# A fusion kernel: weights read into shifted layouts inside the main block, FFN loads on two queues, image squares summed on VectorE

### What does this kernel compute?

```
xs = concat([x] + [x shifted by one pixel in each of 4 directions])   # 15 channels
t  = 16x16 patches of xs, flattened                                  # KP = 3840 values
tn = (t - mean(t)) * rsqrt(var(t) + eps) * gamma + beta
h  = concat([tn @ W + b, txt])                                       # 324 tokens x 192
h  = h + attention(layernorm(h))                                     # 12 heads, a sink
...
y  = gelu(fc1[s]^T y[s] + b1[s]);  y = fc2[s]^T y + b2[s]            # 64 experts s
```

### What was edited?

1. Preparation. The two blocks ahead of the main block are gone. Each engine starts the main block with a `prepare()`. W is read from HBM in the five shifted layouts straight into buffers that the main loop uses later; gamma and beta are read as taps in the same layout. ScalarE scales the first layout, VectorE adds the four others times their taps, TensorE sums the rows for the mean, and VectorE adds that, times the count, to `window_w`. Only semaphores order this work. Loads are issued by SyncE and ScalarE.
2. Squares. TensorE no longer weights and sums the squares (`square_strips`, 18 instructions a batch, and ScalarE's copy of its result). ScalarE squares with the root of the weight as scale, in 5 instructions, and VectorE sums the 9 columns with one strided reduction; `square_sums` stays. The embedding matmuls all move to the first 12 heads.
3. FFN. ScalarE issues the loads of fc2, SyncE those of fc1.

```diff
-EMBED_AT = [0, 5, 1, 0, 2, 0, 0, 0, 1, 0, 0, 4,
-            1, 1, 1, 1, 1, 0, 0, 0, 0, 0, 0, 0]
+EMBED_AT = [0, 5, 1, 1, 2, 1, 1, 1, 1, 1, 1, 3,
+            0, 0, 0, 0, 0, 0, 0, 0, 0, 0, 0, 0]
...
+                def load_shift(engine, n):
+                    src = W.rearrange("(r q s c) d -> s c r q d", r=PATCH, s=5, c=C)[n]
+                    lo, hi, dr = {3: (0, PATCH - 1, 1), 4: (1, PATCH, -1)}.get(n, (0, PATCH, 0))
+                    for copy, k, q0, nq in ((0, EDGE[n], 0, WIN2 - EDGE[n]), (1, 0, WIN2 - EDGE[n], PATCH - WIN2 + EDGE[n])):
+                        rows = spread[n][copy:2 * ROWS:2]
+                        for c in range(C):
+                            engine.dma_start(rows[C * lo + c:C * (hi - 1) + c + 1:C, k:k + nq], src[c, lo + dr:hi + dr, q0:q0 + nq]
+                                             ).then_inc(w_in[n], 16)
...
                 @block.sync
...
+                    def prepare():
+                        sp.wait_ge(cleared, 1)
+                        load_shift(sp, 0)
+                        sp.wait_ge(pool_cleared, 1)
+                        load_taps(sp, gains, gamma, gains_in)
+                        for n in (1, 2):
+                            sp.wait_ge(cleared, n + 1)
+                            load_shift(sp, n)
+                        sp.wait_ge(image_cleared, 1)
...
                 @block.tensor
...
-                            if front and h in (5, 6):
-                                square_strips(b + 2, range(4) if h == 5 else range(4, WIN2))
...
                 @block.scalar
...
+                    def prepare():
...
+                        load_taps(act, offsets, beta, offsets_in)
+                        for n in (3, 4):
+                            act.wait_ge(pool_cleared, n - 1)
+                            load_shift(act, n)
...
+                        act.wait_ge(first_read, 1)
+                        act.wait_ge(gains_in, 16 * TAP_PIECES)
+                        for q in range(WIN2):
+                            last = fn(spread[0][:, q], spread[0][:, q], ACT.Copy, scale=tap(gains, 0, q))
+                        last.then_inc(first_scaled, 1)
...
-                        if front:
-                            strips_mm.wait(act, b + 2)
-                            squares_mm.wait(act, b + 1)
-                            fn(strips[:], ps[:, BK4, 0:PATCHES], ACT.Copy).then_inc(strips_ready.sem, 1)
...
-                            fn(xsq[:], xp[:], ACT.Square).then_inc(sq_ready.sem, 1)
+                            for q0, q1 in ((0, 1), (1, 2), (2, 7), (7, 8), (8, 9)):
+                                last = fn(xsq[:, q0:q1], xp[:, q0:q1], ACT.Square, scale=root[:, q0:q0 + 1])
+                            last.then_inc(sq_ready.sem, 1)
...
                 @block.vector
...
+                        for n in range(1, 5):
+                            dve.wait_ge(w_in[n], 16 * W_PIECES[n])
+                            dve.drain()
+                            for q in range(WIN2):
+                                added = dve.scalar_tensor_tensor(out=window_w[:, q, 0:D], in0=spread[n][:, q], scalar=tap(gains, n, q),
+                                                                 in1=window_w[:, q, 0:D], op0=ALU.mult, op1=ALU.add)
...
+                        if front:
+                            sq_ready.wait(dve, b + 2)
+                            squares_mm.wait(dve, b + 1)
+                            dve.tensor_reduce(sq_sum[:], xsq[:].rearrange("p q n -> p n q"), AX.X, ALU.add
+                                ).then_inc(sq_summed.sem, 1)
                         if att:
                             mt_mm.wait(dve, b, 2)
                             max_in[1].wait(dve, b - 1)
...
             @block.scalar
             def _(act):
+                def load_down(n):
+                    p = n % PAIRS
+                    for j in range(2):
+                        act.dma_start(w2[2 * p + j][:], fc2[2 * n + j].rearrange("(p c) d -> p c d", c=FC)).then_inc(w2_in[p], 16)
+
+                for n in range(PAIRS):
+                    load_down(n)
                 for n in range(NPAIR):
+                    if 0 <= n - 3 and n + 1 < NPAIR:
+                        act.wait_ge(down_mm, n - 2)
+                        load_down(n + 1)
                     act.wait_ge(up_mm, n + 1)
```

More of the change, by code:

```diff
@@ L389, in early_fusion_kernel @@
                 max_in = [Signal(f"max_in{g}", 16) for g in range(2)]
-                embed_mm, strips_mm, squares_mm, xt_mm, v_mm, yt_mm, proj_mm = (
-                    Signal(n, 1) for n in ("embed_mm", "strips_mm", "squares_mm", "xt_mm", "v_mm", "yt_mm", "proj_mm"))
+                embed_mm, squares_mm, xt_mm, v_mm, yt_mm, proj_mm = (
+                    Signal(n, 1) for n in ("embed_mm", "squares_mm", "xt_mm", "v_mm", "yt_mm", "proj_mm"))
                 zt_mm, l_mm, lt_mm, ct_mm, d_mm, ym_mm = (
@@ new lines, in sems @@
+                def sems(*names):
+                    return (work.enter_context(nc.semaphore(n)) for n in names)
+                prepared, pool_prepared, image_cleared = sems("prepared", "pool_prepared", "image_cleared")
+                cleared, pool_cleared = sems("cleared", "pool_cleared")
+                attn_in, slot_in, const_in, mult_in, gains_in, offsets_in = sems(
+                    "attn_in", "slot_in", "const_in", "mult_in", "gains_in", "offsets_in")
+                w_in = list(sems(*(f"w_in{n}" for n in range(5))))
@@ new lines, in load_shift @@
+                def load_shift(engine, n):
[6 more added lines that the diff above has]
+                                             ).then_inc(w_in[n], 16)
+                        if n >= 3:
+                            at, r = (C * PATCH, 0) if n == 3 else (C * PATCH + C, PATCH - 1)
+                            engine.dma_start(rows[at:at + C, k:k + nq], src[:, r, q0:q0 + nq]).then_inc(w_in[n], 16)
@@ new lines, in early_fusion_kernel, with load_taps @@
+                W_PIECES = [6, 6, 6, 8, 8]
+                def load_taps(engine, dst, src, signal):
+                    n = TAPS - 2 * LEAD - 2
+                    for copy, j, first in ((0, 2 * LEAD, 0), (1, 0, 7 * LEAD)):
+                        for v, (lo, hi, dr) in enumerate(((0, PATCH, 0), (0, PATCH - 1, 1), (1, PATCH, -1))):
+                            engine.dma_start(dst[copy:2 * ROWS:2][C * lo:C * hi, v, j:j + n],
+                                             bass.AP(src.tensor, src.offset + RUN * (lo + dr) + first, [[RUN, hi - lo], [1, C], [1, n]])
+                                             ).then_inc(signal, 16)
+                        for v, at, r in ((1, C * PATCH, 0), (2, C * PATCH + C, PATCH - 1)):
+                            engine.dma_start(dst[copy:2 * ROWS:2][at:at + C, v, j:j + n],
+                                             bass.AP(src.tensor, src.offset + RUN * r + first, [[1, C], [1, n]])
+                                             ).then_inc(signal, 16)
@@ L470, in run, with tap @@
+                TAP_PIECES = 10
+                def tap(t, n, q):
+                    j = LEAD * (q - EDGE[n] + 2) + C * n
+                    return t[:, MOVED[n], j:j + 1]
                 def run(step, engine):
@@ L509, in stack, with place_rows @@
                                     sp.dma_start(dst, part[p][:, side, e, :]).then_inc(stack_in.sem, 16)
+                    def prepare():
[7 more added lines that the diff above has]
+                        sp.wait_ge(image_cleared, 1)
+                    def place_rows():
+                        sp.wait_ge(prepared, 1)
+                        sp.wait_ge(pool_prepared, 1)
+                        sp.wait_ge(bias_rows, 1)
+                        sp.dma_start(wqk[HALF:HALF + 1, 0], brow).then_inc(placed, 16)
+                        sp.dma_start(wv[HALF:HALF + 1, 0], bvrow).then_inc(placed, 16)
+                        for i in range(2):
+                            sp.dma_start(kst[i][SINK_ROW:MAX_ROW, :, 0:1], sink_p[:],
+                                         allow_slow_non_contiguous=True).then_inc(placed, 16)
                     def step(b, i):
@@ L513, in step @@
                             load_image(b + 3)
+                        if b == -2:
+                            place_rows()
                         if has(b):
@@ L567, in embed @@
                             mm.then_inc(embed_mm.sem, 1)
[L569 to L583 removed]
                     def square_sums(b):
[L587 removed]
+                        sq_summed.wait(pe, b)
                         for half in range(2):
                             col = 2 * (D + 1) + half
[L590 to L591 removed]
+                            mm = pe.matmul(ps[0:TILE, BK7, col:col + 1], sq_sum[:, TILE * half:TILE * (half + 1)],
+                                           ones[:], start=True, stop=True)
                         mm.then_inc(squares_mm.sem, 1)
@@ L675, in maxima @@
                         mm.then_inc(mt_mm.sem, 1)
+                    def prepare():
```

(142 more changed lines are left out.)

324 lines of the change are left out of this document (83 added, 241 removed).

### What does the profiler show before the change?

The page is one execution under the profiler, slowest core; times in us unless marked ns, Lnnn a source line. Parts: engine busy times, 40 slices in busy tenths (PEclk is TensorE's granted clock), DMA queues, the critical chain, the costliest instruction groups (busy, mean ns, idle before and its releaser), DMA issues. The chain is left out here.

```text
span 3152.2 us, 71273 instructions
## 1 busy us (share of the span) xinstructions
PE 2757.7 (87%) x24706; PEld 1983.3 (63%) x24706; DVE 1720.3 (55%) x7720; ACT 1599.8 (51%) x3234; POOL 1067.5 (34%) x1877
## 2 busy tenths in 40 slices
PE   3069999999999999999999999999999997577856
PEld 3057777777777777777777777777777775344432
DVE  2436666666666666666666666666666664111123
ACT  0036666666666666666666666666666654100000
POOL 2134444444444444444444444444444441000000
PEclk8579999999999999999999999999999997688888
DMA  3333333333333333333333333333333321899979
GB/s 104 49 92 89 92 95 94 91 93 92 91 91 93 96 96 94 97 93 97 95 94 93 95 94 93 94 92 94 91 91 91 92 76 36 206 270 271 255 210 308
DMA packets 368820, 361.12 MB, mean 115 GB/s; under 512 B 32479, under 2 KB 339756, under 8 KB 368205
## 3 DMA queue, kind: packets, MB, share of 16 engines
q1 hardware_dynamic: 344332, 339.13, 39.9%
q10 hardware_dynamic: 24128, 17.42, 1.8%
HBM read 196.51 MB, written 43.25 MB: 76 GB/s over the span
## 5 line engine op out<-in xcount | busy, mean ns | idle before, releaser
L961 DVE CUSTOM_DVE_ANT_0 ps<-ps,late 128x325 f32<-128x325 f32 (+2 forms) x2304 | 748.4, 396 | 7.6 <-PE ps L606 4.0
L813 ACT ACTIVATE prob<-ps 128x590 f32<-128x590 f32 x768 | 501.5, 661 | 183.2 <-PE ps L629 168.4
L563 PE MATMUL ps<-window_w,xp 108*98 108x193 f32 x2304 | 498.7, 335 | 107.3 <-ACT xp L813 107.3
L563 PEld LDWEIGHTS ps<-window_w,xp 108*98 108x98 f32 x2304 | 336.9, 166 | 110.4 <-ACT xp L813 107.4
L606 PE MATMUL ps<-kst,qst 99*128 99x325 bf16 (+2 forms) x2304 | 330.1, 253 | 38.3 <-DVE negmax L961 31.8
L1144 POOL TENSOR_TENSOR rot<-by_cos,by_sin 96x324 f32<-96x324 f32 x128 | 111.8, 873 | 685.9 <-DVE by_sin L1056 685.9
L770 PE MATMUL ps<-xt,wqk 97*96 97x324 f32 (+1 forms) x1024 | 321.0, 446 | 1.7 <-ACT xt L813 1.7
L961 DVE DVE_READ_ACCUMULATOR2_ANT negmax<- 128x1 f32 (+1 forms) x2304 | 318.1, 138 | 0.0
L606 PEld LDWEIGHTS ps<-kst,qst 99*128 99x128 bf16 (+1 forms) x2304 | 199.4, 106 | 183.5 <-DVE negmax L961 136.5
L645 PE MATMUL ps<-prob,vaug 128*32 128x324 f32 (+2 forms) x4608 | 286.2, 340 | 0.0
L1043 DVE RECIPROCAL rden<-ps 98x12 f32<-98x12 f32 (+1 forms) x192 | 43.4, 226 | 385.2 <-PE ps L789 385.2
(11 more groups left out here) (178 smaller groups left out, 5636.5 us busy)
## 6 DMA issues: line engine op xcount, KB each, us to landing
w<-in_L_ffn_fc_weight_dram SPq DMA_DIRECT2D x128, 576.0 KB, 11.7
xw<-in_x_dram SPq DMA_DIRECT2D x384, 189.0 KB
qst<-part SPq DMA_DIRECT2D x768, 60.8 KB
kst<-part SPq DMA_DIRECT2D x768, 60.8 KB
h_held<-h_new SPq DMA_DIRECT2D x64, 288.0 KB, 3.7
residual_image<-h SPq DMA_DIRECT2D x64, 147.0 KB
h_i<-residual_image SPq DMA_DIRECT2D x16, 588.0 KB
out_dram<-h_i ACTq DMA_DIRECT2D x32, 294.0 KB
```

What stands on the lines that cost most here:

```text
L563: mm = pe.matmul(ps[0:TILE, BK7, half * (D + 1):(half + 1) * (D + 1)], xp[:, q, TILE * half:TILE * (half + 1)], window_w[:, q, :], start=( ...
L813: return nc.scalar.activation(out_, in_, f, **kw)
L961: last = dve.tensor_tensor_reduce(out=ps[0:nq, bk, col:col + keys], in0=ps[0:nq, bk, col:col + keys], in1=late[0:nq, gone:gone + keys], sc ...
```

### How long did it take before?

| what | us |
|---|---|
| median of 3 runs | 3160.82 |
| the profiled execution, its own time | 3153.97 |
| span of that execution | 3152.2 |
| busy: TensorE, VectorE, ScalarE, GpSimd | 2757.7, 1720.3, 1599.8, 1067.5 |
| first embedding matmul starts | 163.17 |

### Faster or slower?

Change in run time: -2.5%.

The changed kernel takes 3075.09 us (median of 4 runs, 3062.88 to 3094.23) against 3161.51 us before (4 runs): a ratio of 0.9745, 95% interval 0.9698 to 0.9792. That is 86 us less, inside the range of the prediction. The profiled execution is the longest of the four, 3094.23 us with a span of 3092.4 us.

The account below looks back on a forecast made before the run. The prediction took a chain of barriers to bound the preparation and VectorE the steady state's score heads. From 3160.8 us it took 100 for the preparation, 3 for the FFN and nothing for the squares: 3058 us, range 3005 to 3120.

Parts of the forecast that it names:

- The preparation: Before the first embedding matmul: no HBM round trip or barriers, embedding near 62 us instead of 163.17, 100 us less.
- weighted additions: In the preparation on VectorE: 36 additions, a third of a microsecond each, about 13 us.
- mean and correction: In the preparation, after the weighted additions: mean and corrections take 6 us more.
- the 62 of the estimate: End of the preparation: the first embedding would start near 62 us, 100 us less, all on the path to the end.
- the loads to land, at 40 us: In the preparation: weight loads issued by about 35 us and landed by 40, before the additions.
- VectorE's sum of the squares: Steady state, gap of 2.52 us before the copy of the maxima: strided sum takes 2.6 us, no gain, no loss.
- 3.6 us cost 1 us a step: Steady state: a strided sum of 3.6 us delays every batch by 1 us, 60 us in all.
- a sum that fits its gap: Steady state: a sum of 1.9 us fits before the copy of the maxima and saves about 25 us in all.
- VectorE sets the pace in the score heads: Steady state, some 38 us a batch: VectorE busy almost without a gap, so nothing taken from TensorE there counts.
- A second load queue for the FFN: FFN: transfer engines already 99% busy at 272 GB/s, so a second queue adds little, 3 us.
- The sum: Whole kernel: 3160.8 - 100 - 3, about 3058 us; chance of faster by over 0.5% 0.94.

### Why was the prediction right, and where its steps were off?

The main cause of the measured 86 us is the preparation. Without the round trip of the weights through HBM and the barriers, the first embedding matmul starts at 58.7 us instead of 163.2: 104.5 us, all of which reach the end. No run puts the round trip or the barriers back one by one, so that what each was worth is not shown. With the squares and the embeddings put back where they were and the rest of the change kept, the kernel took 3035.93 us, 0.9606 of before, and its steady state was as long as before (2423.8 against 2424.0 us), so nothing of the preparation's gain is paid for there.

- **The preparation, forecast at 100 us.** Right in the sum: weighted additions from 40.6 to 53 us (12.4 us, forecast 13), then 5.7 us for mean and correction (forecast 6), and the first embedding 3 us earlier than the 62 of the estimate. One term came out by luck. The forecast had the additions wait for the loads to land, at 40 us. The last weights had landed by 33.24 us, and the additions waited for ScalarE, which issued loads until 35.90 us, spent 1.28 us in an instruction named ACT_TABLE_LOAD and then scaled the first layout until 40.49.
- **VectorE's sum of the squares, forecast at 2.6 us in a gap of 2.5 us, so that a step neither gains nor loses.** Here a term was mis-sized. The strided reduction takes 3.34 us. The forecast had 3.6 us cost 1 us a step; by its own points 3.34 us would cost about 0.7 us a step, 47 us in all (an estimate). An undisturbed step became only 0.2 to 0.25 us longer. That the steady state of the profiled execution took 49 us more, close to that figure, is luck, since more than half of it came another way, told below. The two parts of the 0.2 us are seen with the reduction cut to a copy of one column: an undisturbed step then took 37.9 us, so the reduction costs about 0.7 us a step, and the lighter TensorE gives 0.4 back, some 27 us in all. The forecast had 25 us for a sum that fits its gap.
- **What was missing: the clock.** The forecast held that VectorE sets the pace in the score heads, so that nothing taken from TensorE there counts. It did count. In 14 of 61 steps of the changed kernel the mean granted clock of TensorE is between 0.81 and 0.96, and they take 40.35 us or more, up to 45.44; in all steps of up to 39.1 us it is 1.00, as it was before the change. In the longest it falls from 1.00 to 0.50 right behind the stretch in which TensorE waits. With four useless matmuls a step added in the second part, two before each of its two largest waits, and nothing else changed, no step was long and the steady state took 2439.3 instead of 2473.0 us: 33.7 of the 49 us of that execution are the price of the clock, the other 15 that of the longer ordinary step. In another execution of the same steady state, in the kernel with the FFN loads on one queue, only 5 steps were long and it took 2454.0 us; there the clock cost 15 us. The change took work away from TensorE and so lengthened its waits: between 320 and 2400 us those before the heads of the second part rose from 19 to 97 us. The work had kept the clock up.
- **Where the embeddings stand decides where the clock falls.** With the embeddings spread as before and the strided reduction kept, the kernel took 3083.23 us: the waits went to the first part of the step and the clock fell there, with 18 long steps of 61. With the reduction cut to one column and the embeddings left where the change put them it took 3024.91 us, with 5 long steps; whether the reduction adds to the long steps is not shown, since 5 were also left with all of it.
- **A second load queue for the FFN, forecast at 3 us since the transfer engines are 99% busy.** Not refuted: they are 99% busy after it as well, at 266 GB/s. With the loads back on one queue, one run took 3076.4 us, the same as with two, with a steady state 19 us shorter by fewer long steps. From the first expert matmul to the end it took 448.7 us, against 448.6 before the change; six traces with two queues took 430.6 to 445.1. So the second queue may be worth more than 3 us; one execution after the change does not settle it. The Trainium skill ("DMA: Bandwidth & Descriptors", section "Issuing engines are not separate DMA queues") says that transfers started on several engines run on the same 16 engines and save only the time to start them; the busy share of 0.99 with one queue, before the change, and with two, after it, agrees.
- **The sum.** 3058 us forecast, 3075 measured. Between the two profiled executions the change is worth 60 us (spans of 3152.2 and 3092.4), 43 less than the 103 forecast, and the 49 us of the steady state are the reason. The medians give 86 us: the profiled execution after the change was the longest of four, 19 us over their median, and the one before was 7.5 us under its own. By estimate, the steady state of a median execution takes some 20 to 30 us back, not 49.

### What carries over to other kernels?

Before work is taken off TensorE because another engine sets the pace, ask what that work fills: where TensorE then waits more often, its clock can fall, and the stretches behind the wait, which are its own, take longer (the first score matmul of a head took 0.30 us at the full clock and up to 0.45 at the lower one). Read the steps one by one, not their mean: an ordinary step of 38.6 us and 14 long ones call for another cure than a step of 39.25 us. And compare two executions of the same code before a number of long steps is explained: here it was 14 in one and 5 in another. A reduction moved to VectorE has to be sized with its stride, and placed with a look at what GpSimd does in the same microseconds.

### What did the runs show that was not expected?

- VectorE's reduction with a stride of 784 bytes takes 3.34 us for 1764 elements a partition, 1.9 ns each. Reductions of contiguous rows, of 128 and 64 elements (`lmax`), took 0.28 and 0.21 us, a slope of 1.1 ns an element; additions of contiguous rows, of 784 and 196 elements, took 0.96 and 0.36 us, a slope of 1.0. ScalarE shows about the same ratio, 3.37 us for a copy with that stride in its output against 1.67 for a square without. The Trainium skill ("SBUF — State Buffer", section "Door 1: The DMA port swizzle") says that accesses which go to a new 16-byte line each pay a penalty; the trace agrees, with a factor of 1.7 to 2.0.
- An addition of two SBUF operands on VectorE holds up GpSimd: an operation of 18 elements a partition took 1.23 us beside it, 0.22 us otherwise, and the strided reduction, with one operand, did not do that (at most 0.227 us in the changed kernel). The Trainium skill ("GPSIMD Engine Reference", section "Specifications") names contention with VectorE instructions that have two SBUF inputs; this run shows it. Here it cost 2.2 us a step, as the trace reads by way of TensorE's clock: the kernel with these additions took 3197.78 us, although they are 0.9 us shorter than the reduction.
- The clock fell although no single wait of TensorE was longer than 1.3 us between 320 and 2400 us; with the embeddings spread as before and the strided reduction kept, none was longer than 0.5 us. The Trainium skill ("TensorE: Matmul & The Clock Gate", section "HAM oscillation — how this bites in real kernels") tells of a kernel that goes back to the lower clock in each tile because of its waits; the kernel with contiguous additions does so in each step.
